# Windowed cross-attention with a feed-forward layer: softmax sums and normalisation per quad of blocks instead of per octet, and pipeline lags one slot shorter

## The edit

An octet's sum, reciprocal and normalisation become those of one quad, with twice as many instructions of half the width. The lags go from 2, 3, 4, 5, 6 slots to 1, 2, 3, 4, 5. The tiles of sums and reciprocals shrink to a quad, and the waits count quads. In the last step the output projection's two parts are put into slots 2 and 4 instead of 4 and 6. The order inside a slot is as before.

```diff
--- before.py
+++ after.py
@@ -36,10 +36,8 @@
 NU = T // QB
 LEFT = WIN // 2
 TP = (NU - 1) * QB + KB
-OCT = 8
 NQ = NU // 4
-NO = NU // OCT
-CELLS = OCT * NB
+CELLS = 4 * NB
 SLOTS = 8
 GROUPS, IN_F, OUT_F = 4, 512, 512
 NIB = 8
@@ -48,8 +46,8 @@
 MASKED = -1e30
 
 
-SUM_LAG, NORM_LAG = 2, 3
-TURN_LAG, REST_LAG, VALUE_LAG = 4, 5, 6
+SUM_LAG, NORM_LAG = 1, 2
+TURN_LAG, REST_LAG, VALUE_LAG = 3, 4, 5
 S_BANKS = 3
 LAST_ON_BANK = {0: 6, 1: 7, 2: 5}
 
@@ -92,11 +90,6 @@
     if s >= lag:
         return [(at, s - lag)] if cur else []
     return [(at.shift(-1), s - lag + SLOTS)] if done else []
-
-
-def lagged_octet(s, lag, cur, done, at):
-
-    return [(st, k // 2) for st, k in lagged(s, lag, cur, done, at) if k % 2 == 0]
 
 
 def build(nc, x, ctx_in, wq, bq, wk, bk, wv, bv, wo, bo, qweight, qzeros, scales, g_idx, bias, out):
@@ -133,7 +126,7 @@
         v_parts = sb("v_parts", [P, 2, 2 * NU * KB], F16)
         v_diag = sb("v_diag", [P, 2 * 2, NU, HH, NB, HD], F16)
         row_max = sb("row_max", [P, S_BANKS, 16], BF16)
-        probs = sb("probs", [P, NU // OCT, OCT, NB, KB])
+        probs = sb("probs", [P, NQ, 4, NB, KB])
         row_sum = sb("row_sum", [P, 2, CELLS])
         inv_sum = sb("inv_sum", [P, 2, CELLS])
         pt = sb("pt", [P, 2, 2, 4, P], F16)
@@ -273,7 +266,7 @@
 
         def bank_of_probs(k):
 
-            return probs[:, k // 2, 4 * (k % 2):4 * (k % 2) + 4, :, :].rearrange("p u b w -> p (u b w)")
+            return probs[:, k, :, :, :].rearrange("p u b w -> p (u b w)")
 
         def zeros_of_q(half):
             return q_diag[:, half, :, :, :].rearrange("p u h t -> p (u h t)").bitcast(F32)
@@ -433,18 +426,18 @@
                 pool.tensor_tensor(half_of_blocks(v_parts[:, 1, :], part), half_of_blocks(vt32[:, :], part),
                                    half_of_blocks(v_parts[:, 0, :], part), ALU.subtract).then_inc(v_rest, 1)
 
-            def normalise(at, o):
-                pool.wait_ge(inverted, at.after(NO, o))
-                src = probs[:, o, :, :, :].rearrange("p u b w -> p (u b) w")
-                pool.tensor_tensor(src, src, inv_sum[:, o % 2, :].unsqueeze(2).broadcast_to([P, CELLS, KB]),
+            def normalise(at, q):
+                pool.wait_ge(inverted, at.after(8, q))
+                src = probs[:, q, :, :, :].rearrange("p u b w -> p (u b) w")
+                pool.tensor_tensor(src, src, inv_sum[:, q % 2, :].unsqueeze(2).broadcast_to([P, CELLS, KB]),
                                    ALU.mult).then_inc(normed, 1)
 
             def step(at, done2, done, cur, nxt):
                 for s in range(SLOTS):
                     if nxt and s == 2:
                         root(at.shift(1), mean_var, x_var, rstd, shift, x_rstd)
-                    for st, o in lagged_octet(s, NORM_LAG, cur, done, at):
-                        normalise(st, o)
+                    for st, q in lagged(s, NORM_LAG, cur, done, at):
+                        normalise(st, q)
                     if done and s == 7:
                         root(at.shift(-1), mean_var2, x1_var, rstd2, shift2, x1_rstd)
                     if cur and s in (0, 2):
@@ -562,7 +555,7 @@
                 act.wait_ge(shifted, at.after(8, k))
                 if at.k > 0:
 
-                    act.wait_ge(turned, at.shift(-1).after(8, 2 * (k // 2) + 1))
+                    act.wait_ge(turned, at.shift(-1).after(8, k))
                 act.activation(bank_of_probs(k),
                                ps_s[k % S_BANKS][:, :], ACT.Exp, scale=float(HD) ** -0.5).then_inc(exped, 1)
 
@@ -706,15 +699,15 @@
                                   ps_s[k % S_BANKS][:, :].rearrange("p (c w) -> p c w", w=KB),
                                   AX.X, ALU.max).then_inc(maxed, 1)
 
-            def invert(at, o):
-                dve.wait_ge(exped, at.after(8, 2 * o + 1))
-                dve.tensor_reduce(row_sum[:, o % 2, :], probs[:, o, :, :, :].rearrange("p u b w -> p (u b) w"),
+            def invert(at, q):
+                dve.wait_ge(exped, at.after(8, q))
+                dve.tensor_reduce(row_sum[:, q % 2, :], probs[:, q, :, :, :].rearrange("p u b w -> p (u b) w"),
                                   AX.X, ALU.add).then_inc(summed, 1)
-                dve.wait_ge(summed, at.after(NO, o))
-                if at.k > 0 or o >= 2:
-
-                    dve.wait_ge(normed, at.before(NO) + o - 1)
-                dve.reciprocal(inv_sum[:, o % 2, :], row_sum[:, o % 2, :]).then_inc(inverted, 1)
+                dve.wait_ge(summed, at.after(8, q))
+                if at.k > 0 or q >= 2:
+
+                    dve.wait_ge(normed, at.before(8) + q - 1)
+                dve.reciprocal(inv_sum[:, q % 2, :], row_sum[:, q % 2, :]).then_inc(inverted, 1)
 
             def rest_of_probs(at, q):
                 dve.wait_ge(p_main, at.after(8, q))
@@ -807,8 +800,8 @@
                         v_diagonals(at, 1, range(s - 5, s - 4))
                     if nxt and s == 7:
                         turn_v(at.shift(1), 1)
-                    for st, o in lagged_octet(s, SUM_LAG, cur, done, at):
-                        invert(st, o)
+                    for st, q in lagged(s, SUM_LAG, cur, done, at):
+                        invert(st, q)
 
             first = Step(0, 0)
             dve.wait_ge(iotas, 2)
@@ -930,7 +923,7 @@
 
             def turn_probs(at, q):
 
-                pe.wait_ge(normed, at.after(NO, q // 2))
+                pe.wait_ge(normed, at.after(8, q))
                 if at.k > 0 or q >= 2:
                     pe.wait_ge(p_rest, at.before(8) + q - 1)
                 elif q == 1:
@@ -938,7 +931,7 @@
                     pe.wait_ge(dequant, 4 * KC)
                 for j in range(4):
                     last = pe.transpose(ps_t[q % 2][:, j * P:(j + 1) * P],
-                                        probs[:, q // 2, 4 * (q % 2) + j, :, :].rearrange("p b w -> p (b w)"),
+                                        probs[:, q, j, :, :].rearrange("p b w -> p (b w)"),
                                         ident[:, :])
                 last.then_inc(turned, 1)
 
@@ -1014,10 +1007,10 @@
                         project_v(at.shift(1), s - 4)
                     if done and (nxt or cur) and s in (5, 6):
                         project_out(at.shift(-1), s - 5, nxt)
-                    if done and not cur and s in (4, 6):
+                    if done and not cur and s in (2, 4):
 
                         for pr in range(PAIRS):
-                            project_out(at.shift(-1), pr, nxt, (range(0, 6), range(6, NQ))[s // 6])
+                            project_out(at.shift(-1), pr, nxt, (range(0, 6), range(6, NQ))[s // 4])
 
             first = Step(0, 0)
             pe.wait_ge(wt_copied, 3)
```

## The computation

```python
def xattn(x, cond):                      # x is layer-normed, cond is the context
    q, k, v = Wq x + bq, Wk cond + bk, Wv cond + bv      # pointwise over 64 channels
    # 8 heads of 8 channels; k and v padded by 8 left and 7 right
    dots = einsum('bhdt,bhdtw->bhtw', q, k_windows) * 8 ** -0.5   # window of 16
    out  = einsum('bhtw,bhdtw->bhdt', softmax(dots), v_windows)
    return Wo out + bo

def ffn(x):                              # x is layer-normed
    W = dequantised 4-bit weights, 512 x 512, groups of 128
    return (x @ W).astype(float16) + bias

x = x + xattn(layernorm(x), ctx)
x = x + ffn(layernorm(x))
```

## Where the time went without the edit

| | before |
|---|---|
| Time, median of 3 runs | 369.34 us (368.83 to 371.48) |
| Time of the profiled execution | 371.43 us |
| Its span | 369.6 us |
| VectorE (DVE) busy | 293.3 us (79%) |
| TensorE matmul (PE) busy | 280.8 us (76%) |
| ScalarE (ACT) busy | 274.6 us (74%) |
| GpSimd (POOL) busy | 167.6 us (45%) |
| Chain that ended last, by engine | DVE 34%, ACT 22%, issue 19%, PE 13%, POOL 6% |

### Its profile

How to read it: one execution, slowest core, us unless ns; L and a number is a source line. 1 busy time by engine, 2 the same in 40 slices (tenths; PEclk the granted TensorE clock), 3 DMA queues, 4 the chain that set the end, 5 groups by cost and what they waited for, 6 DMA issues and landing times.

```text
span 369.6 us, 9944 instructions
## 1 busy us (share of the span) xinstructions
PE 280.8 (76%) x3805; PEld 191.4 (52%) x3805; DVE 293.3 (79%) x494; ACT 274.6 (74%) x625; POOL 167.6 (45%) x123
## 2 busy tenths in 40 slices
PE   0755766769967897789589896789688978686834
PEld 0313323665655655556386565556645676654621
DVE  5225999998789979897949888998899789987433
ACT  2741536889878988898759979897989888568631
POOL 4291255367254744475346735572547254323000
PEclk9995569989999999999969999999999989899978
DMA  4557304820661357134722266126700641102101
GB/s 128 129 77 96 113 2 53 166 48 25 86 134 15 114 71 150 14 106 60 165 21 86 61 113 87 52 82 74 141 29 30 87 79 11 59 3 59 59 0 57
DMA packets 148554, 27.14 MB, mean 73 GB/s; under 512 B 135573, under 2 KB 139801, under 8 KB 148509
## 3 DMA queue, kind: packets, MB, share of 16 engines
q1 hardware_dynamic: 148508, 26.51, 36.9%
HBM read 13.91 MB, written 4.19 MB: 49 GB/s over the span
## 4 chain that ended last, share of the span: by engine, by line
DVE 34%; ACT 22%; issue 19%; PE 13%; POOL 6%; SPq 3%; DMA 1%; ACTq 0%; POOLq 0%; DVEq 0%
DVE v_diag L699 8%; ACT att L592 5%; DVE row_sum L711 4%; DVE row_max L705 4%; ACT pt L581 3%; PE ps_m L972 3%; ACT probs L566 3%; DVE x L730 3%; DVE stats L660 3%; POOL rstd L416 3%; DVE pt L721 3%; PE ps_m L986 2%; POOL probs L439 2%; ACT v_parts L558 2%; DVE vt L688 2%
## 5 line engine op out<-in xcount | busy, mean ns | idle before, releaser
L439 POOL TENSOR_TENSOR probs<-probs,inv_sum 128x1024 f32<-128x1024 f32 x32 | 61.2, 1914 | 65.4 <-DVE inv_sum L717 65.4
L956 PEld LDWEIGHTS ps_o<-pt,v_diag 128*128 128x128 f16 x1536 | 52.6, 99 | 53.9 <-issue 42.7
L956 PE MATMUL ps_o<-pt,v_diag 128*128 128x64 f16 x1536 | 56.8, 195 | 26.7 <-ACT att L592 12.7
L592 ACT ACTIVATE att<-ps_o 32x128 f32<-32x128 f32 x256 | 67.7, 265 | 5.3 <-PE ps_o L956 3.0
L566 ACT ACTIVATE probs<-ps_s 128x512 f32<-128x512 f32 x64 | 38.4, 600 | 44.5 <-PE ps_s L927 44.2
L917 PE MATMUL ps_s<-k_diag,q_diag 128*128 128x64 f16 x1536 | 60.7, 200 | 8.0 <-DMA q_diag<-q_parts 6.3
L699 DVE TENSOR_SCALAR v_diag<-v_parts,batch_of_row 128x2048 f16<-128x2048 f16 x64 | 62.4, 1007 | 5.0 <-PE ps_o L956 4.9
L917 PEld LDWEIGHTS ps_s<-k_diag,q_diag 128*128 128x128 f16 x1536 | 58.8, 103 | 10.3 <-issue 9.5
L721 DVE TENSOR_TENSOR pt<-ps_t,pt 128x512 f16<-128x512 f32 x64 | 43.7, 683 | 19.0 <-ACT pt L581 18.9
L433 POOL TENSOR_TENSOR v_parts<-vt,v_parts 128x1024 f16<-128x1024 f32 x16 | 37.6, 2347 | 40.2 <-ACT v_parts L558 40.2
L705 DVE TENSOR_REDUCE row_max<-ps_s 128x16 bf16<-128x512 f32 x64 | 42.0, 656 | 14.2 <-PE ps_s L917 14.0
(11 more groups left out here) (88 smaller groups left out, 396.8 us busy)
## 6 DMA issues: line engine op xcount, KB each, us to landing
x_sb<-in_x SPq DMA_DIRECT2D x8, 512.0 KB, 3.5
c_sb<-in_ctx SPq DMA_DIRECT2D x8, 512.0 KB, 4.1
k_diag<-k_parts SPq DMA_DIRECT2D x32, 128.0 KB, 2.4
q_diag<-q_parts SPq DMA_DIRECT2D x128, 32.0 KB, 2.4
xr_sb<-in_x SPq DMA_DIRECT2D x8, 512.0 KB, 3.9
result<-x SPq DMA_DIRECT2D x16, 256.0 KB, 2.0
x<-in_L_ffn_qweight SPq DMA_DIRECT2D x4, 256.0 KB, 4.8
bias_sb<-in_L_ffn_bias SPq DMA_DIRECT2D x1, 128.0 KB
```

The costliest lines, as they stand in the source:

```text
L439: pool.tensor_tensor(src, src, inv_sum[:, o % 2, :].unsqueeze(2).broadcast_to([P, CELLS, KB]), ALU.mult).then_inc(normed, 1)
L592: op = act.activation(*of_head(at, q, h), ACT.Copy)
L956: last = pe.matmul(ps_o[:, cell:cell + 64], v_diag[:, vp * 2 + half, 4 * q + j, :, :, :] .rearrange("p h b c -> p (h b c)"), pt[:, q % 2, ...
```

## On the chip

Slower: a run takes 11.6% more time than it did.

The changed kernel takes 412.9 us (411.7 to 416.7), against 370.1 us for the kernel before in the same comparison: a ratio of 1.116, 95% interval 1.108 to 1.124. It is slower by about 43 us, more than twice what was forecast. The profiled execution took 416.71 us, with a span of 414.9 us. It was the slowest of the changed kernel's runs, so the two profiles lie 45.3 us apart (414.9 and 369.6 us) where the medians differ by 43, and figures per step are read from these two.

A forecast was written before the change was run, and what follows sets the result against it. VectorE and ScalarE were taken to limit the steady state together. From 369.3 us, about +20 for seven steps growing 2.5 to 3 us each and -2 for the drain gave 387 us, 372 to 397 for 8 in 10.

The forecast's parts named there:

- The place and the order of events: TensorE's slot 1: quad 4's value product waits for v_diag; slot 1's exponentials slip 5.3 us, next maxima 236.6 instead of 234.0.
- The work behind the wait: From v_diag's end to the next maxima: product 0.87 us, then 1.5 us from the shift's start to the scores' end.
- ScalarE has 4.7 us idle, about half absorbs the slip: In a 38 us stretch, ScalarE's 4.7 us idle absorbs slip by about half; a step grows 2.5 to 3 us.
- The added work of the quads, 0.8 us per step, mostly inside the growth: Four more sums, reciprocals and hand-overs per step add about 0.8 us to VectorE, mostly inside the step's growth.
- The drain, -2 us: End of the kernel: a slot shorter, with its last sum and normalisation halved, about -2 us.
- the other side: VectorE reaches v_diag sooner, later slots absorb the slip, drain shorter: about 365 us; faster by over 1% given 0.09.

## Review

### Why the prediction was right in direction and wrong in size

The main cause of the 43 us is one wait. The shorter lag puts the value product of quad 4 at the head of TensorE's slot 1, and that product needs the half of v_diag that VectorE finishes only at the end of its own slot 1. TensorE runs in order, so shift, transposes and next scores stand behind it, and with them the exponentials and the next maxima. Two runs show it from both sides: with v_diag written one slot earlier and all else as changed, the kernel takes 379.3 us instead of 412.9; with only that wait brought forward in the kernel before, 369.2 becomes 413.8 us.

- **The place and the order of events: right.** The prediction named the product, the wait, the exponentials of slot 1 slipping by 5.3 us and the maxima of slot 2 coming late. In the trace these exponentials start 11.1 us after the step's first maxima instead of 5.9, ScalarE is idle for 5.88 us before them, and the time from the maxima of slot 1 to those of slot 2 grew by 3.6 us (6.65 to 10.24).
- **The work behind the wait was priced at full speed: this is the step that failed most.** The time from v_diag's end to the next maxima was summed from durations of the kernel before, put at 2.5 us in all (its terms, 0.87 and 1.5, make 2.4), and is 4.1 us. Those durations were read at a granted clock of 1.00 (2.4 GHz). After 4.6 us without matmuls the clock is 0.50, which is 1.2 GHz, and the product takes 1.46 us instead of 0.86, the scores 1.49 instead of 0.86, the feed-forward matmuls 2.88 instead of 1.90. ScalarE then waits a second time, 2.13 us, for the feed-forward matmuls. With 16 matmuls put into the wait, whose result is thrown away, the clock stays at 1.00, the time from v_diag to the maxima is 2.3 us, that second wait is 0.16 us, and the kernel takes 400.1 us. So keeping the clock up behind this wait is worth 12.8 us here, half of the 26 us that the prediction was short, and it had no term for it. The other half lies in the points below, and part of it is the clock again, at the end of the kernel. The Trainium skill says, in TensorE: Matmul & The Clock Gate, Part 1, that "the default state is throttled, and activity releases the throttle"; by that rule a wait makes the work behind it slower, and the trace agrees for this wait, with 1.46 against 0.86 us for the product, while the wait of 1.76 us at this product before the change left it at 0.87 us.
- **"ScalarE has 4.7 us idle, about half absorbs the slip": somewhat too much.** It counted on about 2.4 us. In the trace 1.8 us of ScalarE's idle time were taken up: 1.17 us in slot 2 are gone, and 1.34 in slot 6 became 0.75. Against that stand the two new waits of 5.88 and 2.13 us, so a step grew from 37.9 to 44.2 us, by 6.3, where 2.5 to 3 were forecast. With the 16 matmuls in the wait a step takes 41.4 us and has grown by 3.5 us. Even that is not a step at full clock throughout, as TensorE still ran at 0.50 for some 3 us of it ahead of the wait; what this costs is open.
- **The added work of the quads, 0.8 us per step, mostly inside the growth: roughly right.** With quads and the old lags the kernel takes 377.9 against 369.2 us, 1.1 us per step. In the changed kernel it does not come on top: the wait alone costs 44.6 us, wait and quads together 43. Why they don't add up was not separated.
- **The drain, -2 us: wrong sign.** From the last maxima to the end it takes 5.1 us longer, 43.9 against 38.8 us. TensorE waits for v_diag there once more, 4.2 us, and its product takes 1.46 us again, so the wait is met eight times and not seven. With v_diag written a slot earlier it is 38.0 us. That is 0.8 us less than before, and 1.9 less than the 39.9 us of quads with the old lags.
- **Not foreseen:** in the first step TensorE waits 3.62 us with quad 1's transposes until the weights' dequantisation gives up a PSUM bank, since the transposes come a slot earlier. The first step is 4.4 us longer (43.8 against 39.4). With v_diag written earlier it is still 43.5 us, against 39.6 with quads and the old lags.

For the other side, the prediction named an earlier v_diag through the halved sums. This did come about, and was too small: v_diag ends 9.1 us after the step's first maxima instead of 10.0, but VectorE's slot 1 still holds the rest of x2t and the moments before it, and the product now wants it at the head of TensorE's slot 1.

### What to carry to other kernels

When a lag in a software pipeline is shortened, check for each moved operation what else it reads beyond the data that the lag counts, here v_diag, and where its writer stands in its own engine's order; the waits that count are those at the head of a slot on an in-order engine. If it is too early, move the writer as well: one line brought back 33.6 of 43 us. When you price a new wait of TensorE, price the matmuls behind it at the clock that the trace shows after such waits, and look which engines wait for those slower matmuls in turn. Idle time of another engine takes up the delay only where it comes after the wait: here 1.8 of 4.7 us per step. In this kernel the shorter lags, with v_diag moved as well, shortened the end by 1.9 us against quads with the old lags and lengthened the first step by 3.9, so they gained nothing (379.3 against 377.9 us), while going over to quads cost 8.7 us.

### What the runs showed of the hardware that was not expected

- TensorE had a granted clock of 0.50 for the 4.1 us behind a wait of 4.6 us, in which VectorE was at work for 4.3 us, and 1.00 again by 266 us. In the same step it was 0.50 from 252 to 255 us as well, after TensorE had stood still for 2.07 us. Before the change, a wait of 1.76 us at the product that reads v_diag left the product at 0.87 us.
- Transposes follow that clock: four of 128x128 f32 took 1.06 us at 0.50 and 0.60 us at 1.00. So do small products (24 of 64 columns: 1.46 and 0.86 us).
- Sixteen matmuls of 512 columns whose result is thrown away, 3.62 us of TensorE in each such wait, made the kernel 12.8 us faster than without them.
- Halving a VectorE reduction of 1024 elements saves less than half: 1208 ns became 673, and the reciprocal of 32 elements, 353 ns, became 253 for 16. If the rest of the time goes with the number of elements, both point to some 140 to 150 ns that do not shrink (an estimate: 2 x 673 - 1208 = 138; 2 x 253 - 353 = 153).
- With quads and the old lags VectorE's addition of the bias (512 f16 elements) took 2.35 us instead of 0.42 in five steps, each time with GpSimd at work on v_parts for 2.07 us of it. What slows it was not tested.
